# Image rows loaded onto partitions for the circular convolution of a GroupNorm, convolution and attention block

**Profiler page.** One profiled execution on the slowest core, in us unless ns is written; L12 is line 12 of the kernel. 1 busy time (PEld: TensorE's weight loads), 2 busy tenths in 40 slices (PEclk: granted clock), 3 DMA queues, 4 the chain that ended last, 5 costly groups with the idle time before them and its releaser, 6 DMA issues.

```text
span 387.7 us, 8675 instructions; the slowest of 8 cores (375.7 to 387.7 us)
## 1 busy us (share of the span) xinstructions
PE 352.9 (91%) x2881; PEld 289.2 (75%) x2881; DVE 306.8 (79%) x949; ACT 266.7 (69%) x607; POOL 256.8 (66%) x340
## 2 busy tenths in 40 slices
PE   7696798998999989889999998999999999998985
PEld 2464577886887778778878886888788888886852
DVE  6379267653799989986899999899988888888695
ACT  1378248633887878776878886888788888885152
POOL 8145113002478898876979886898899989987141
PEclk9667799999999999996999999999999999999699
DMA  7998200000000000000000000300000030000016
GB/s 194 223 163 188 52 2 3 2 3 2 2 3 1 1 3 0 2 0 3 0 3 0 3 0 2 124 3 3 1 1 2 3 125 2 0 3 1 2 35 214
DMA packets 3335, 13.26 MB, mean 34 GB/s; under 512 B 1228, under 2 KB 2316, under 8 KB 2604
## 3 DMA queue, kind: packets, MB, share of 16 engines
q1 hardware_dynamic: 3292, 12.72, 13.7%
HBM read 7.91 MB, written 4.82 MB: 33 GB/s over the span
## 4 chain that ended last, share of the span: by engine, by line
PE 57%; DVE 11%; issue 9%; DMA 9%; POOL 8%; ACT 3%; SPq 2%; POOLq 0%; DVEq 0%; ACTq 0%
DMA shared<-in_circ 9%; PE p_out L779 4%; PE p_out L733 4%; PE p_tok L706 4%; PE p_hid L686 3%; PE p_out L686 3%; PE p_hid L687 3%; PE p_hid L688 3%; PE p_out L687 3%; PE p_out L688 3%; PE p_qkv L686 3%; PE p_qkv L687 3%; PE p_qkv L688 3%; PE p_ch L567 2%; PE p_root L640 2%
## 5 line engine op out<-in xcount | busy, mean ns | idle before, releaser
L461 POOL TENSOR_TENSOR hid_lo<-hid,hid_hi 128x448 fp32r<-128x448 f32 x55 | 62.4, 1154 | 0.7 <-ACT hid_hi L1282 0.7
L1275 ACT ACTIVATE hid<-p_hid,b 128x448 f32<-128x448 f32 x84 | 53.6, 638 | 7.4 <-PE p_hid L688 4.7
L1268 ACT ACTIVATE first<-p_qkv 112x192 f32<-112x192 f32 x112 | 36.7, 328 | 31.6 <-PE p_qkv L688 30.1
L1282 ACT CAST hid_hi<-hid 128x448 fp32r<-128x448 f32 x84 | 48.2, 574 | 7.1 <-PE p_out L688 6.2
L1411 POOL TENSOR_TENSOR ln_r<-ln_ve,pool_k 112x4 f32<-112x4 f32 x28 | 28.2, 1008 | 26.6 <-DVE ln_ve L997 26.0
L1420 POOL TENSOR_TENSOR xn_lo<-xn,xn_hi 96x448 fp32r<-96x448 f32 x28 | 31.9, 1139 | 10.6 <-ACT xn_hi L1252 10.5
L1013 DVE TENSOR_REDUCE ss<-first 112x32 f32<-112x384 f32 x56 | 30.6, 547 | 9.8 <-ACT first L1269 9.8
L686 PE MATMUL p_qkv<-w_qkv_lo,xn_hi 128*112 128x288 f32 x112 | 35.7, 319 | 0.0
L1269 ACT COPY first<-p_qkv 112x192 f32<-112x192 f32 x112 | 35.6, 318 | 0.0
L686 PE MATMUL p_out<-hid_lo,w_2p_hi 128*96 128x448 f32 x84 | 31.6, 377 | 3.3 <-issue 3.3
L467 POOL TENSOR_TENSOR shared<-shared,y 112x384 f32<-112x384 f32 x27 | 23.5, 876 | 16.5 <-DVE y L1054 16.5
(11 more groups left out here) (214 smaller groups left out, 1022.7 us busy)
## 6 DMA issues: line engine op xcount, KB each, us to landing
x<-in_x SPq DMA_DIRECT2D x3, 1176.0 KB, 22.7
out<-x SPq DMA_DIRECT2D x3, 1176.0 KB, 5.6
shared<-in_circ SPq DMA_DIRECT2D x2, 1176.0 KB
out<-x SPq DMA_DIRECT2D x7, 168.0 KB, 2.9
x<-in_x SPq DMA_DIRECT2D x3, 336.0 KB, 4.8
hid<-in_fc_w SPq DMA_DIRECT2D x2, 144.0 KB, 5.4
const<-in_consts SPq DMA_DIRECT2D x1, 208.0 KB, 5.5
x<-in_x SPq DMA_DIRECT2D x1, 168.0 KB, 6.5
```

The source lines that it names most:

```text
L461: ops.tensor_tensor(hid_lo[:, m], hid[:, m], hid_hi[:, m].bitcast(F32), ALU.subtract).then_inc(s_hid_lo[m], 1)
L1268: nc.scalar.activation(sqr[:, k, :], src[0:TOK, 0:2 * C], ACT.Square, scale=ROOT_SCALE)
L1275: nc.scalar.activation(hid[:, m], p_hid[:, 0:TILE], ACT.Silu, bias=b_1[:, m:m + 1]).then_inc(s_silu, 1)
L1282: nc.scalar.copy(hid_hi[:, m], hid[:, m]).then_inc(s_hid_hi, 1)
```

**Timings so far.**

| what | value |
|---|---|
| time, median of 3 runs | 383.69 us (383.05 to 385.39) |
| span of the profiled execution, slowest core | 387.7 us (cores 375.7 to 387.7) |
| busy: PE, DVE, ACT, POOL | 352.9, 306.8, 266.7, 256.8 us |
| granted TensorE clock, by core | 0.952 to 0.982 |
| DMA | 13.26 MB, 3335 packets |

**Computes.**

```python
B, C, S = 32, 96, 56
def _gn(v, G=32, eps=1e-05):            # GroupNorm, three channels a group
    g = v.reshape(B, G, C // G, S, S)
    m = jnp.mean(g, axis=(2, 3, 4), keepdims=True)
    s = jnp.var(g, axis=(2, 3, 4), keepdims=True)
    return ((g - m) / jnp.sqrt(s + eps)).reshape(v.shape)

def _L0_conv_ref(x, weight, bias, meta_pe):   # weight (C, 1, S, 1): along h, circular
    x = x + meta_pe                            # (1, C, S, 1)
    x_cat = jnp.concatenate([x, x[:, :, :-1, :]], axis=2)
    out = jax.lax.conv_general_dilated(x_cat, weight, window_strides=(1, 1), padding='VALID',
                                       dimension_numbers=('NCHW', 'OIHW', 'NCHW'), feature_group_count=C)
    return out + bias[None, :, None, None]

def _L1_conv_ref(x, ...):                      # per image, tokens = pixels
    ...                                        # layer norm, mid = silu(xn @ fc1_w + fc1_b) @ fc2_w, q, k, v = xs @ qkv_w
    attn = jnp.einsum('bhld,bhle->bhde', k, v) # k and q normalised; one small matrix per head and image
    o = 0.5 * v + 1.0 / math.pi * jnp.einsum('bhld,bhde->bhle', q, attn)
    o = o / jnp.linalg.norm(o, axis=-1, keepdims=True) + mid
    return o @ proj_w + proj_b                 # back to (B, C, S, S)

x = x + _L0_conv_ref(_gn(x), ...)              # first half: per channel a 56-tap circular filter along h
x = x + _L1_conv_ref(_gn(x), ...)              # second half
```

**Modification.** The four turns are gone. Image rows are loaded from DRAM straight onto partitions h, the first 48 channels (64 for image 0) from partition 0 and the others from partition 64 (`rows_of`, runs of 56 floats, that is 224 bytes), beside the channel-wise load of the same image. The normalisation is folded into the filter: a 57th row holds an offset per output row, against a row of ones. Image 0 uses the unscaled filter, with offsets divided by the norm's scale; its products go back by `conv_back`, now two matmuls of 64-channel tiles for each column w (112 in all) and VectorE multiplies them by the scale as it adds. This happens before the loop, alone. For images 1 to 3 VectorE scales the 56 taps per channel (the identity is added to tap 0), the 168 values per channel go to DRAM, and the 56x56 circulant is read back from there with overlapping runs of 56 floats. Their convolution (six parts of eight channel pairs) lies in the loop, and its result goes to DRAM (`rows_d`) and back onto channels, again in runs of 56 floats, over `x1`; there is no back transpose and no add for these images. Statistics of images 2 and 3 lie in the loop as well, and filling matmuls before late convolution parts are dropped (`KEEP_LATE`). The diff, cut to its core:

```diff
-CONV_GROUPS = [[0, 1], [2, 3]]
-CONV_CH = 8
-CONV_PARTS = C // CONV_CH
-XG_RING, SCALE_AHEAD = 4, 2
 SECOND = 64
 CTOK = SECOND + S
-COLUMNS = (0, SECOND)
+CONV_CH = 8
+HALVES_0 = ((0, 0, SECOND), (SECOND, SECOND, C))
+HALVES = ((0, 0, C // 2), (SECOND, C // 2, C))
+FILTER_ROWS = S + 1
+BLOCKS = [(0, 16), (16, 32), (32, 48), (48, 64)]
+R_TAPS, R_POS = 0, 2 * S
+R_COLS = R_POS + S
+G_COLS = 3 * S
+def halves(i):
+    return HALVES if i else HALVES_0
+def parts_of(i):
+    return (halves(i)[0][2] - halves(i)[0][1]) // CONV_CH
+def in_both(i, p):
+    return CONV_CH * (p + 1) <= halves(i)[1][2] - halves(i)[1][1]
+def part_count(i, p):
+    return sum(parts_of(j) for j in range(i)) + p + 1
 LAG_QKV, LAG_FC2, LAG_KEY, LAG_A, LAG_FOLD, LAG_QA = 1, 2, 2, 2, 3, 9
...
+KEEP_FIRST, KEEP_LAST, KEEP_LATE = 16, 6, 0
+KEEP = dict(mean=4, var=4, conv=2, back=1)
...
-BETWEEN = [
-    [("setup", 3)] + stats("in", 2),
...
-    columns(2)[6] + columns(3)[0],
-    joined(columns(3)[1:3]),
-    joined(columns(3)[3:5]),
...
+def opening():
+    aggr, mean, var, offset = gn_steps("in", 0)
+    steps = kept([("pos", 0)] + stats("in", 0) + [aggr, ("pos", 1), mean, ("pos", 2), var, offset] + conv_parts(0))
+    setups = {1: 0, 2: 1, 3: 2, 4: 3, 5: 4}
+    for q, back in enumerate(quads("back", 0)):
+        steps += kept([back]) + ([("setup", setups[q])] if q in setups else [])
+        steps += [("stats", "mid", 0, q - 1)] * (q > 0)
+    aggr, mean, var, shift = gn_steps("mid", 0)
+    next_image = stats("in", 1)
+    steps += [("stats", "mid", 0, QUADS - 1), aggr] + next_image[:2] + kept([mean]) + next_image[2:4] + kept([var]) + next_image[4:]
+    aggr_1, mean_1, var_1, filter_1 = gn_steps("in", 1)
+    return steps + [shift, aggr_1] + kept([mean_1, var_1]) + [filter_1, ("keep", KEEP_LAST)]
+FILL_GAPS = (1, 3, 4, 7, 9, 11)
+PARTS = [
+    (conv_parts(1), [9, 10, 11, 12, 13, 14]),
+    (stats("in", 2), [14, 15, 16, 17, 18, 19, 20]),
+    (gn_steps("in", 2), [21, 23, 25, 27]),
+    (stats("mid", 1), [27, 27, 28, 28, 29, 30, 31]),
+    (gn_steps("mid", 1), [32, 33, 34, 35]),
+    (conv_parts(2), [40, 41, 42, 43, 44, 45]),
+    (stats("in", 3), [48, 49, 50, 51, 52, 53, 54]),
+    (gn_steps("in", 3), [55, 57, 59, 61]),
+    (stats("mid", 2), [62, 63, 64, 65, 66, 67, 68]),
+    (gn_steps("mid", 2), [69, 70, 72, 74]),
+    (conv_parts(3), [75, 76, 77, 78, 79, 80]),
+    (stats("mid", 3), [93, 94, 95, 96, 97, 98, 99]),
+    (gn_steps("mid", 3), [100, 102, 104, 106]),
 ]
-FILLING = 8
-def opening():
...
+PLACED = sorted(((place, step) for steps, places in PARTS for place, step in zip(places, steps)), key=lambda x: x[0])
...
+        rows_0 = shared[0:CTOK].rearrange("p n c -> p (n c)")[:, 0:S * SECOND].rearrange("p (w c) -> p w c", c=SECOND)
+        circ = sb("circ", [SECOND + FILTER_ROWS, SECOND, S])
+        filt = sb("filt", [C, R_COLS])
...
+        scaled = sb("scaled", [C, B - 1, G_COLS])
...
-        xt = sb("xt", [CTOK, C, B * WP])
+        xt_0 = sb("xt_0", [SECOND + FILTER_ROWS, SECOND, S])
+        xt_1, xt_2 = sb("xt_1", [SECOND + FILTER_ROWS, C // 2, S]), sb("xt_2", [SECOND + FILTER_ROWS, C // 2, S])
+        xt = [xt_0, xt_1, xt_2, xt_0]
...
+            sp.dma_start(vecs[:], vecs_d).then_inc(s_vecs, 16)
+            sp.dma_start(filt[:], filter_d).then_inc(s_vecs, 16)
...
+            def rows_of(i, low, high):
+                return x[i, low:high].rearrange("c h w -> h c w")
+            def ones(i):
+                for row, low, high in halves(i):
+                    sp.dma_start(xt[i][row + S:row + S + 1, 0:high - low], ones_d[:, 0:(high - low) * S]).then_inc(s_ones[i], 16)
+            def image_rows(i):
+                for row, low, high in halves(i):
+                    sp.dma_start(xt[i][row:row + S, 0:high - low], rows_of(i, low, high)).then_inc(s_xt[i], 16)
+            def scaled_filter(i):
+                sp.wait_ge(s_scaled, i)
+                sp.dma_start(scaled_d[i - 1], scaled[:, i - 1, :]).then_inc(s_scaled_d[i], 16)
+                sp.wait_ge(s_scaled_d[i], 16)
+                sp.wait_ge(s_conv, part_count(i - 1, parts_of(i - 1) - 1))
+                for row, low, high in halves(i):
+                    first = scaled_d[i - 1].offset + low * G_COLS
+                    sp.dma_start(circ[row:row + S, 0:high - low],
+                                 bass.AP(scaled_d.tensor, first + 1, [[1, S], [G_COLS, high - low], [1, S]])).then_inc(s_circ[i], 16)
+                    sp.dma_start(circ[row + S:row + S + 1, 0:high - low],
+                                 bass.AP(scaled_d.tensor, first + 2 * S, [[C * G_COLS, 1], [G_COLS, high - low], [1, S]])).then_inc(s_circ[i], 16)
+            def to_channels(i):
+                sp.wait_ge(s_conv_out, part_count(i, parts_of(i) - 1))
+                for row, low, high in halves(i):
+                    sp.dma_start(rows_d[i - 1, :, low:high], xt[i][row:row + S, 0:high - low]).then_inc(s_rows_d[i], 16)
+                sp.wait_ge(s_rows_d[i], 32)
+                last_row = rows_d[i - 1].offset + (S - 1) * C * S
+                sp.dma_start(x1[:, i, :].rearrange("c (h w) -> c h w", w=S),
+                             bass.AP(rows_d.tensor, last_row, [[S, C], [-C * S, S], [1, S]])).then_inc(s_rows[i], 16)
+            for b, (start, end) in enumerate(BLOCKS):
+                for row, low, high in HALVES_0:
+                    if low + start < high:
+                        sp.dma_start(circ[row:row + S, start:end], circ_d[:, low + start:low + end]).then_inc(s_block[b], 16)
+                        sp.dma_start(xt[0][row:row + S, start:end], rows_of(0, low + start, low + end)).then_inc(s_block[b], 16)
+                if b == 0:
+                    ones(0)
             for dst, src in weights:
                 sp.dma_start(dst, src).then_inc(s_const, 16)
             sp.dma_start(x1[:, 1, :], x_d[1]).then_inc(s_load[1], 16)
+            image_rows(1)
+            ones(1)
+            scaled_filter(1)
             sp.dma_start(x1[:, 2, :], x_d[2]).then_inc(s_load[2], 16)
-            for r, col in enumerate(COLUMNS):
-                sp.dma_start(circ[col:col + S], circ_d).then_inc(s_circ[r], 16)
-            for i in range(3, B):
-                sp.dma_start(x1[:, i, :], x_d[i]).then_inc(s_load[i], 16)
+            to_channels(1)
+            image_rows(2)
+            ones(2)
+            scaled_filter(2)
+            sp.wait_ge(s_conv_pe, 1)
+            sp.dma_start(x1[:, 3, :], x_d[3]).then_inc(s_load[3], 16)
+            image_rows(3)
+            ones(3)
+            to_channels(2)
+            scaled_filter(3)
+            to_channels(3)
...
-            def conv_fwd(i, q):
-                dst = bank_for(("fwd", i, q))
...
+            def conv(i, p):
+                dst = bank_for(("conv", i, p))
+                if i == 0:
+                    b = next(b for b, (_, end) in enumerate(BLOCKS) if CONV_CH * p < end)
+                    pe.wait_ge(s_block[b], 64 if in_both(i, p) else 32)
+                    if p == 0:
+                        pe.wait_ge(s_ones[0], 32)
+                        pe.wait_ge(s_circ[0], 32)
+                elif p == 0:
+                    pe.wait_ge(s_xt[i], 32)
+                    pe.wait_ge(s_ones[i], 32)
+                    pe.wait_ge(s_circ[i], 64)
+                if not is_early(("conv", i, p)):
                     keep_clock(dst, KEEP_LATE)
                 pe.matmul(dst[0:C, 0:1], ident[0:C, 0:C], ident[0:C, 0:1], start=True, stop=True)
-                for k in range(n_ch):
-                    c = n_ch * p + k
-                    for r in COLUMNS:
-                        mm = pe.matmul(dst[r:r + S, N * k:N * k + N], circ[r:r + S, c, :], xt[r:r + S, c, w:w + N],
+                for j in range(CONV_CH):
+                    c = CONV_CH * p + j
+                    for row, _, _ in halves(i)[:2 if in_both(i, p) else 1]:
+                        mm = pe.matmul(dst[row:row + S, S * j:S * j + S], circ[row:row + FILTER_ROWS, c, :], xt[i][row:row + FILTER_ROWS, c, :],
                                        start=True, stop=True)
                 mm.then_inc(s_conv, 1)
...
                 dst = bank_for(("back", i, q))
                 if q == 0:
-                    g = next(g for g, images in enumerate(CONV_GROUPS) if i in images)
-                    pe.wait_ge(s_conv_out, part_count(g, CONV_PARTS - 1))
...
+                    pe.wait_ge(s_conv_out, part_count(i, parts_of(i) - 1))
+                    pe.wait_ge(s_pad, len(padded) + 1)
+                for k in range(CH * PAIR):
+                    w, to = CH * PAIR * q + k, slice(S * k, S * k + S)
+                    for row, low, _ in HALVES_0:
+                        mm = pe.matmul(dst[low:low + SECOND, to], rows_0[row:row + S, w, :], ident[row:row + S, row:row + S], start=True, stop=True)
                 mm.then_inc(s_back, 1)
...
             def gn_stats(norm, i, t):
                 if norm == "mid":
-                    dve.wait_ge(s_back_out, quad_count(i, t))
```

(91 more changed lines are left out.)

127 lines of the change are left out of this document (33 added, 94 removed).

**Predicted.** Until the loop a load and then the chain around the convolution were taken to bound the kernel, in the loop a TensorE chain with little slack; 383.7 - 27 - 2 + 9 = 363.7 us, predicted 363, range 350 to 379.

**After the run.** Run time went up by 3.2%.

The changed kernel takes 395.96 us (median of 4 runs, 393.0 to 396.68) against 383.66 before: a ratio of 1.032 (95% interval 1.026 to 1.037), 12 us slower. Some executions of either kernel are slower as a whole, with cores of one die at a lower clock; every ratio and every mean over timed runs in this document is over the others.

What follows compares the result with a forecast made beforehand.

Steps and rivals of the forecast that it cites:

- The shorter opening: Before the loop: first product at 28 us, loop start near 61 us instead of 88.4, 27 us saved.
- the product at 81.7 us: Opening of the kernel before: taken as the opening's last product, with the second norm taking 6.8 us after it.
- The sum is near zero: In the loop: 14 more convolution parts and 14 statistics against 21 back quads and their adds leaving, perhaps 2 us less.
- the wait for image 1's filter: Loop start: scaled filter's write and read back make image 1's products, in slots 1 and 2, wait some 5 us.
- that for its way back: Loop start: image 1's convolution result returns through DRAM, awaited by statistics in slot 4, another 4 us.
- The named way to a slower end: Image transfers: short runs at a quarter rate, about 30 us each; 60 us of DMA waits, end near 395 us.

**Why the prediction was wrong.**

The forecast was 363 us, and the kernel takes 396. The main cause: the forecast put the work that enters and leaves the loop at a sum near zero, and the loop became 27 us longer. The change moves the products of three images into the loop, 18 parts where 4 stood before, and there they cost TensorE's whole time: with seven eighths of the products of images 2 and 3 left out, the median core was 8.8 us faster and the kernel as fast as before (ratio 0.9985; its slowest core lost 13.4 us, the other 4.6 of them spread between the cores). With a slower start of the loop this gave back what the shorter opening saved. And in the new opening TensorE's clock falls to half on one core or another, which the metric, the slowest core, counts in full.

- **The shorter opening: near, but part of it only moved.** Forecast was a first product at 28 us, a loop start at 61 us and 27 us saved. The first product starts at 25 to 26 us, the first tile of the loop at 59.1 on the median core, 24.9 us earlier. But image 1's norm now holds the first tile's transposes back (4 us instead of 1), so by these transposes core 0 is only 20.6 us earlier (62.8 against 83.4). One reading behind the sum was wrong without harm to it: the product at 81.7 us in the trace before is not the last of the opening, as three more start at 82.93, 84.97 and 86.96; what ends there are the back transposes of image 0.
- **"The sum is near zero" for the loop: this step failed, and it is the main cause.** The forecast set 18 parts and 14 statistics against 4 parts and 21 groups of back transposes and adds, perhaps 2 us less. On the chip the loop's 27 steps became 26.5 us longer on core 0 (268.5 against 242.0 us), with TensorE busy for 245.98 us of them instead of 227.53. Even the plain count was not zero: products of 18.6 us and one-column matmuls ahead of the parts of 5.3 came in, against 12.4 of transposes, 4.1 of products, 1.7 of filling and 1.0 of one-column matmuls, 4.7 us more. The mean granted clock of the 27 steps is 0.97 instead of 1.00, which as an estimate is worth up to 8 us more (0.03 times 268.5). And a sum over the whole loop hides where the work stands. In tiles 7 to 9 VectorE was the full engine before (16.96 of 17.10 us, TensorE 15.56) and TensorE is after (21.89 of 23.60); in tiles 13 to 15 TensorE was full before (18.50 of 18.50) and after (25.15 of 25.30). Length and TensorE's busy time grew alike, 6.5 and 6.3 us, 6.8 and 6.7. With seven eighths of these products left out both fell alike (4.4 and 4.3 us), and spread over twice as many gaps they cost the same. What left the loop gave little back: of all stretches only the later steps (tile 15 to 27) became shorter, by 3.2 us. In the run without seven eighths of the products of images 2 and 3 the 27 steps were still 18 us longer than before; the points below say what is known of that.
- **The start of the loop: the waits were named and mis-sized, the mechanism was not named.** The forecast gave 5 us to the wait for image 1's filter and 4 to that for its way back. TensorE waited 0 to 3.7 us for the filter, about 1 us at the median of the cores, and nothing waited for the way back: on core 0 it landed by 106.4 us, and its first reader, a VectorE instruction, ran at 112.2, behind VectorE's own earlier work. Yet tile 0 to 3 takes 29.8 us instead of 20.7. Loading the filter early changed nothing there (30.3), filling TensorE's idle time alone made it 33.6, both together 27.2: TensorE idles along the first tile's chain and for the filter, and after either stretch its clock is at half. The Trainium skill says in "TensorE: Matmul & The Clock Gate" (What's actually happening) that "the default state is throttled, and activity releases the throttle"; the trace agrees, with a granted clock of 0.50 from 66 to 76 us on core 0 of the changed kernel and 1.00 there on every core but one when both idle stretches were closed. Before, four parts and four groups of back transposes lay in this stretch and filled it. Of the 9.1 us, 2.6 are shown to be clock and filter; the other 6.5 are left at full clock, in part 3 us of image 1's norm ahead of the first transposes. How the rest divides was not tested.
- **The slowest core: not in the forecast.** The metric is the slowest of eight cores. It stood 3.2 us above the median core before and 10.2 after. In the profiled execution the slowest core did the back transposes of image 0 at a granted clock of 0.50 and others at 1.00. With more filling matmuls in the opening the distance fell to 3.7 us, and the kernel's ratio to 1.024, not clearly below 1.032, as the median core paid 3.7 us for the filling. So of the 12 us, about 5 are the median core's and 7 the spread's (10.2 less 3.2). With the row loads in long runs, and no filling, the products of the opening started 6 to 8 us later and the distance was 3.1 us: which condition in the opening makes a core's clock fall is open.
- **The named way to a slower end: its time, 395 us, was met, its reason was not.** It supposed short runs of 224 bytes at a quarter of the rate. The way back to channels, 1176 KB in such runs, took 8.6 us from issue to landing on core 0, and 7.7 in long runs. With all short runs made long, the same bytes at the same places, the kernel did not become faster (ratio 1.032), and no stretch from tile 0 to 27 became shorter by more than 1 us. That the time agrees is luck.
- Two differences of the loop are measured but not settled. Tile 3 to 6 (+5.6 us) has 4.8 of them in its last step, where all seven statistics of image 1's second norm fall and VectorE is busy 14.51 of 15 us (104 to 119 us, core 0). In front of them stands one VectorE instruction, of the scaling of image 2's filter, that takes 2.66 us; for images 1 and 3 the same instruction takes 0.25. TensorE idles 3.63 us behind this work, and its mean granted clock in the next 4 us (112 to 116) is 0.71. No run takes that instruction out, and the kernel before has one like it (2.15 us, otherwise 0.22) in the same step at 123.8 us without such a cost. Core 0:

```profile
109.63 2.66 DVE L1009 TENSOR_SCALAR scaled<-conv_pe,gn_level 96x56 f32<-96x56 f32 x1
113.82 0.54 PE L683 MATMUL p_tok<-const,xs 96*112 96x96 f32 x2 [3.63 <-DVE a_acc L1110]
```

Tile 9 to 13 (+3.4 us) is the other; no run bears on it.

**What to carry to other kernels.**

Before counting work that moves into a loop against work that leaves it, ask for every stretch which engine sets its length: what leaves an engine that was waiting gives little back, and what enters one that is full costs its whole time. An opening made shorter and thinner can also take away work that kept TensorE's clock up, and where the slowest of eight cores counts, one core with a half-clock stretch takes the gain of all (it makes 7 of the 12 us here). When one edit that removes a wait changes nothing, look for a second wait right behind it, and remove both in one run.

**What the runs showed of the hardware.**

- Short runs were cheaper than I thought: the same 1176 KB from DRAM to SBUF took 8.6 us in runs of 224 bytes and 7.7 in long runs (core 0, medians of three transfers; 8.6 to 9.5 and 7.1 to 8.8 over the eight cores), 1.12 times and not four times. The Trainium skill, "DMA: Bandwidth & Descriptors" (Why small descriptors are slow (HBM only)), puts 27% of overhead on a 256-byte descriptor; the 12% measured here, from issue to landing, are less.
- A small transfer can land late beside large ones: 21 KB landed after 5.4 to 6.3 us beside short-run transfers and after 13.0 to 13.7 beside long-run ones, over the eight cores. What holds it is not shown.
- One VectorE instruction of 96x56 values took 0.25 us twice and 2.65 to 2.66 us once, at the same place of the program on each of the eight cores. In the kernel before another VectorE instruction, of 96x1 values, does the like (0.22 us, once 2.15 to 2.17 on each core). No run tells why; core 0:

```profile
L1009 DVE TENSOR_SCALAR scaled<-conv_pe,gn_level x3: 246/247/2661, 62.7 to 173.2; 96x56 f32<-96x56 f32 x3
```
